# Residual rows in a ring of three buffers with the sum in place, and a new order of steps on three engines

### What does this kernel compute?

```python
def _layer(x, style, w, b, mw, mb, typ):
    s = style @ mw.T + mb
    weight = SCALE * w * s[:, None, :, None]
    demod = lax.rsqrt(jnp.sum(weight * weight, axis=(2, 3)) + EPS)
    weight = weight * demod[:, :, None, None]
    if typ == 'same':
        out = jax.vmap(_conv_same)(x, weight) + b[None, :, None]
    elif typ == 'upsample':
        out = jax.vmap(_conv_up)(x, weight.transpose(0, 2, 1, 3)) + b[None, :, None]
        out = _blur(out, 2.0 * blur_k, (1, 1))
    elif typ == 'downsample':
        xb = _blur(x, blur_k, (2, 2))
        out = jax.vmap(_conv_down)(xb, weight) + b[None, :, None]
    return out
...
logits = x_flat @ gate_w.T + expert_bias
top1 = jnp.argmax(logits, axis=-1)
one_hot = jax.nn.one_hot(top1, E, dtype=x_flat.dtype)
base_out = jnp.einsum('bth,oh->bto', x, W_up)
z = jnp.einsum('nh,erh->ner', x_flat, lora_A)
d = jnp.einsum('ner,ehr->neh', z, lora_B) * SCALE
delta = jnp.einsum('neh,ne->nh', d, one_hot)
return base_out + delta.reshape(B, T, H)
...
x = x + _L0_ffn_ref(_L0_cond_ref(x, cond_512, ...), ...)
```

### Which lines change?

The single buffer for rows of x and the two for sums become a ring of three: pair i uses block i % 3, its rows land there and the sum is written over them. The loads of the first three pairs go out as soon as the weights have left the tile, and that of the fourth once the first store is done. The last pair is stored in three pieces, one behind each sum, where before there were two. The lists of steps of ScalarE, VectorE and TensorE are put in another order; no step is added or dropped. VectorE's list (not shown in the cut diff) is changed in the same manner: among others `r_taps()` moves ahead of `edge_h_scale()`, `qr_table_lo()` ahead of `edge_u_scale()`, the pieces `ffn_lo(0, 4)` and `ffn_lo(0, 6)` behind `ffn_lo(2, 0)`, and in the last part `h_split(3, 1)` moves behind `add(1, 2)` and `add(2, 0)` ahead of `yt_out(3, 1)`.

```diff
@@ -154,7 +154,6 @@
         Y = sb("Y", [P, 2, S])
 
         rows = sb("rows", [P, 3, T])
-        OUT, XR = rows[:, 0:2, :], rows[:, 2, :]
         lb_raw = stage[0:3 * ER, 1, 0:T]
         raw_slots = [stage[:, 0, :], stage[:, 1, :]] + [
             rows[:, :, :].rearrange("p a t -> p (a t)")[:, CH // 2 * 3 * P * h:CH // 2 * 3 * P * (h + 1)] for h in range(2)] + [
@@ -179,8 +178,9 @@
 
         l_mod, l_sq, l_ends, l_lora, l_htab, l_qtab, l_vtab, l_w1, l_w3 = sems("l_mod l_sq l_ends l_lora l_htab l_qtab l_vtab l_w1 l_w3")
         l_ffn = [sem(f"l_ffn{n}") for n in range(6)]
+        xr_landed = [sem(f"xr_landed{n}") for n in range(3)]
         x0_landed = [sem(f"x0_landed{a}") for a in range(2)]
-        x_landed, xr_landed = [sem("x_landed_even"), sem("x_landed_odd")], sem("xr_landed")
+        x_landed = [sem("x_landed_even"), sem("x_landed_odd")]
         out_stored = [sem(f"out_stored{p}") for p in range(2)]
 
         pool_zeros, dve_zeros, warm_ready, ident_ready = sems("pool_zeros dve_zeros warm_ready ident_ready")
@@ -310,6 +310,9 @@
                 sp.dma_start(ffn_raw(r, CH // 2 * half, CH // 2 * (half + 1)),
                              (ffn_w0, ffn_w1, ffn_w2)[r][:, CH // 2 * half:CH // 2 * (half + 1), :]
                              ).then_inc(l_ffn[2 * r + half], 16)
+
+            def load_rows(i):
+                sp.dma_start(rows[:, i % 3, :], x_rows[i]).then_inc(xr_landed[i % 3], 16)
 
             def load_taps(layer, low, high, landed):
 
@@ -341,19 +344,23 @@
             sp.wait_ge(wt_lo[0], 4)
             sp.dma_start(lb_raw, lora_b3).then_inc(l_lora, 16)
             sp.wait_ge(wt_lo[1], 4)
-            sp.dma_start(XR, x_rows[0]).then_inc(xr_landed, 16)
+            load_rows(0)
             sp.wait_ge(xs_lo, split_upto(1, 1))
             load_x(3)
-            for i in range(1, PAIRS):
-                sp.wait_ge(added, 3 * i)
-                sp.dma_start(out_rows[i - 1], OUT[:, (i - 1) % 2, :]).then_inc(out_stored[(i - 1) % 2], 16)
-                sp.dma_start(XR, x_rows[i]).then_inc(xr_landed, 16)
-            cut = REG[2][0] - GA
-            for n, cols in ((2, slice(0, cut)), (3, slice(cut, T))):
-                sp.wait_ge(added, (PAIRS - 1) * 3 + n)
-                sp.dma_start(out_rows[PAIRS - 1][:, cols], OUT[:, (PAIRS - 1) % 2, cols]).then_inc(out_stored[(PAIRS - 1) % 2], 16)
+            load_rows(1)
+            load_rows(2)
+            for i in range(PAIRS - 1):
+                sp.wait_ge(added, 3 * (i + 1))
+                sp.dma_start(out_rows[i], rows[:, i % 3, :]).then_inc(out_stored[i % 2], 16)
+                if i == 0:
+                    sp.wait_ge(out_stored[0], 16)
+                    load_rows(3)
             last = (PAIRS - 1) % 2
-            sp.wait_ge(out_stored[last], 16 * ((PAIRS - 1) // 2 + 2))
+            for r in range(3):
+                first, end = max(REG[r][0] - GA, 0), REG[r][0] + REG[r][1] - GA
+                sp.wait_ge(added, (PAIRS - 1) * 3 + r + 1)
+                sp.dma_start(out_rows[PAIRS - 1][:, first:end], rows[:, (PAIRS - 1) % 3, first:end]).then_inc(out_stored[last], 16)
+            sp.wait_ge(out_stored[last], 16 * ((PAIRS - 1) // 2 + 3))
             sp.wait_ge(out_stored[1 - last], 16 * (PAIRS // 2))
@@ -571,85 +578,85 @@
             h_table0(1)
             square_weights()
             root()
+            edge_taps()
             t_scale0(0)
             t_scale0(1)
-            edge_taps()
             h_from_psum(0, 0)
+            qr_table_hi()
+            q_scale0(0)
+            q_scale0(1)
             split_x(1, 0)
-            q_scale0(0)
             h_columns(0, 0)
-            q_scale0(1)
-            qr_table_hi()
             scale_t(1, 0)
             scale_t(1, 1)
-            split_x(1, 1)
+            h_from_psum(0, 1)
             r_from_psum(0, 0)
             r_from_psum(0, 1)
+            h_columns(0, 1)
             ffn_hi(0, 0)
-            h_from_psum(0, 1)
...
@@ -922,13 +929,11 @@
             def add(j, r):
                 dve.wait_ge(f_psum, 3 * j + r + 1)
                 if r == 0:
-                    dve.wait_ge(xr_landed, 16 * (j + 1))
-                    if j >= 2:
-                        dve.wait_ge(out_stored[j % 2], 16 * (j // 2))
+                    dve.wait_ge(xr_landed[j % 3], 16 * (j // 3 + 1))
                 n0, n = REG[r]
                 lo = max(n0, GA)
-                nc.vector.tensor_tensor(OUT[:, j % 2, lo - GA:n0 + n - GA], fB[r][:, lo - n0:n],
-                                        XR[:, lo - GA:n0 + n - GA], ALU.add).then_inc(added, 1)
+                own = rows[:, j % 3, lo - GA:n0 + n - GA]
+                nc.vector.tensor_tensor(own, fB[r][:, lo - n0:n], own, ALU.add).then_inc(added, 1)
 
             u, u_bias = u_edge[:, 1:1 + EDGES * 4, :], u_edge[:, 10, :]
             v, v_in = v_edge[:, 1:1 + EDGES * 3, :], v_edge[:, 8:12, :]
...
@@ -1345,8 +1350,8 @@
             make_q0()
             edge_u()
             make_r0()
+            edge_v()
             conv_h(1, 0)
-            edge_v()
             make_q(1)
             edge_y()
             conv_y0(0)
@@ -1358,89 +1363,89 @@
             make_q(2)
             conv_y(1, 0)
             ffn(0, 0, 0, 6)
+            ffn(0, 1, 0, 6)
             ffn(0, 0, 6, 12)
             ffn(0, 0, 12, 18)
+            ffn(0, 1, 6, 12)
+            make_r(2)
+            ffn(0, 2, 0, 6)
+            turn_y(1, 0)
             ffn(0, 0, 18, 24)
-            ffn(0, 1, 0, 6)
-            turn_y(1, 0)
-            ffn(0, 1, 6, 12)
             ffn(0, 1, 12, 18)
...
             ffn(2, 1, 12, 18)
+            ffn(2, 2, 0, 6)
+            turn_z(2)
             ffn(2, 1, 18, 24)
             conv_y(3, 1)
-            turn_z(2)
-            ffn(2, 2, 0, 6)
+            low_rank(2, 0)
             ffn(2, 2, 6, 12)
             turn_y(3, 1)
+            low_rank(2, 1)
             ffn(2, 2, 12, 18)
-            low_rank(2, 0)
             ffn(2, 2, 18, 24)
-            low_rank(2, 1)
+            ffn(3, 1, 0, 6)
             ffn(3, 0, 0, 6)
             ffn(3, 0, 6, 12)
             ffn(3, 0, 12, 18)
             ffn(3, 0, 18, 24)
-            ffn(3, 1, 0, 6)
             low_rank(2, 2)
             ffn(3, 1, 6, 12)
             ffn(3, 1, 12, 18)
             turn_z(3)
+            ffn(3, 2, 0, 6)
             ffn(3, 1, 18, 24)
+            ffn(3, 2, 6, 12)
             low_rank(3, 0)
-            ffn(3, 2, 0, 6)
+            ffn(3, 2, 12, 18)
             low_rank(3, 1)
-            ffn(3, 2, 6, 12)
-            ffn(3, 2, 12, 18)
             ffn(3, 2, 18, 24)
             low_rank(3, 2)
```

More of the change, by code:

```diff
@@ L594, in _ @@
             scale_t(2, 0)
-            h_columns(0, 1)
             h_columns(1, 0)
             y_from_psum(0, 0)
+            split_x(1, 1)
             scale_t(2, 1)
-            ffn_hi(1, 0)
+            h_split(1, 0)
+            r_from_psum(1, 0)
             yt_out(0, 0)
-            r_from_psum(1, 0)
             y_from_psum(0, 1)
-            h_split(1, 0)
             r_from_psum(1, 1)
             r_split(1, 0)
+            ffn_hi(1, 0)
+            yt_out(0, 1)
             h_from_psum(1, 1)
-            yt_out(0, 1)
-            scale_t(3, 0)
[L609 to L614, removed]
+            ffn_hi(2, 0)
+            q_split(2, 0)
+            h_columns(1, 1)
+            q_split(2, 1)
+            ffn_hi(1, 1)
+            r_split(1, 1)
+            y_from_psum(1, 0)
+            scale_t(3, 0)
             h_split(1, 1)
-            r_split(1, 1)
             split_x(2, 0)
             split_x(2, 1)
-            ffn_hi(2, 0)
+            r_from_psum(2, 0)
+            scale_t(3, 1)
+            yt_out(1, 0)
             ffn_hi(2, 1)
-            yt_out(1, 0)
+            h_sum_out(2, 0)
             y_from_psum(1, 1)
-            r_from_psum(2, 0)
             lora_hi()
-            h_sum_out(2, 0)
             z_out(0)
+            r_from_psum(2, 1)
             h_sum_out(2, 1)
-            r_from_psum(2, 1)
             yt_out(1, 1)
@@ L631, in _ @@
             q_split(3, 1)
+            h_columns(2, 0)
             r_split(2, 0)
-            h_columns(2, 0)
             h_split(2, 0)
+            h_columns(2, 1)
             split_x(3, 0)
+            y_from_psum(2, 0)
+            r_split(2, 1)
+            h_sum_out(3, 0)
             r_from_psum(3, 0)
[L637 to L640, removed]
             h_split(2, 1)
@@ L646, in _ @@
             r_split(3, 0)
+            z_out(1)
             h_sum_out(3, 1)
+            yt_out(2, 1)
             h_split(3, 0)
-            z_out(1)
-            yt_out(2, 1)
+            r_from_psum(3, 1)
             h_columns(3, 1)
-            r_from_psum(3, 1)
             y_from_psum(3, 0)
@@ L973, in edge_y_bias @@
                 nc.vector.tensor_scalar(y_fix[:], y_fix[:], conv_b[:, 3:4], None, ALU.add).then_inc(edges_ready, 1)
+            h_table_sum()
             first_scale()
-            h_table_sum()
+            all_scales()
             h_table_lo()
```

(133 more changed lines are left out.)

### Where does the old version spend its time?

One profiled execution on the slowest core, in us unless ns is written; L12 is line 12 of the kernel. 1 busy time (PEld: TensorE's weight loads), 2 busy tenths in 40 slices (PEclk: granted clock), 3 DMA queues, 4 the chain that ended last, 5 costly groups with the idle time before them and its releaser, 6 DMA issues.

```text
span 111.2 us, 1923 instructions; the slowest of 8 cores (110.0 to 111.2 us)
## 1 busy us (share of the span) xinstructions
PE 104.0 (94%) x691; PEld 99.0 (89%) x691; DVE 84.2 (76%) x197; ACT 57.7 (52%) x107; POOL 10.8 (10%) x36
## 2 busy tenths in 40 slices
PE   4979969999999999999999999999999999999960
PEld 4868659989879999999999999999999999999950
DVE  5379999999999999999999979899869224250040
ACT  5150787999999379974564628462661032000000
POOL 6001350010023000008000002002000000000000
PEclk9999999999999999999999999999999999999999
DMA  3698889999502205600003930000000471005704
GB/s 81 106 264 148 247 230 300 322 310 314 212 25 65 77 6 172 186 18 0 0 6 139 164 75 0 3 6 0 0 0 6 169 159 49 0 0 203 146 28 189
DMA packets 5352, 12.30 MB, mean 111 GB/s; under 512 B 576, under 2 KB 2624, under 8 KB 5344
## 3 DMA queue, kind: packets, MB, share of 16 engines
q1 hardware_dynamic: 5344, 12.19, 39.3%
HBM read 10.09 MB, written 2.10 MB: 110 GB/s over the span
## 4 chain that ended last, share of the span: by engine, by line
PE 67%; DVE 7%; DMA 6%; issue 6%; ACT 6%; SPq 6%; DVEq 0%; ACTq 0%
PE f1B L1315 15%; PE f2B L1315 12%; PE f0B L1315 12%; PE yB L1286 8%; DMA X<-x_pairs 6%; PE qrB L1259 3%; PE tB L1299 3%; PE h0B L1286 2%; PE qrB L1239 2%; ACT WT L563 2%; PE h1B L1286 2%; PE qrB L1251 2%; PE h0B L1205 1%; PE h1B L1205 1%; DVE Y L890 1%
## 5 line engine op out<-in xcount | busy, mean ns | idle before, releaser
L1315 PE MATMUL f2B<-WT,YT 128*128 128x384 f32 x96 | 18.5, 340 | 0.0
L1315 PE MATMUL f1B<-WT,YT 128*128 128x384 f32 x96 | 18.3, 339 | 0.0
L1315 PEld LDWEIGHTS f1B<-WT,YT 128*128 128x128 f32 x96 | 16.5, 188 | 0.0
L1315 PEld LDWEIGHTS f2B<-WT,YT 128*128 128x128 f32 x96 | 16.5, 188 | 0.0
L1315 PE MATMUL f0B<-WT,YT 128*128 128x292 f32 x96 | 14.2, 298 | 0.0
L1315 PEld LDWEIGHTS f0B<-WT,YT 128*128 128x128 f32 x96 | 13.4, 189 | 0.0
L890 DVE SCALAR_TENSOR_TENSOR Y<-yB,d_all,mid 128x510 f32<-128x510 f32 x8 | 6.0, 746 | 5.5 <-ACT mid L544 4.6
L558 ACT ACTIVATE zT<-tB 96x128 fp32r<-96x128 f32 x4 | 1.1, 269 | 16.4 <-PE tB L1322 16.4
L1286 PE MATMUL yB<-G,RR 128*128 128x256 f32 x72 | 9.6, 282 | 0.0
L1286 PEld LDWEIGHTS yB<-G,RR 128*128 128x128 f32 x72 | 9.0, 189 | 0.0
L399 POOL COPY Y<-y_fix 128x2 f32<-128x2 f32 x8 | 3.8, 489 | 40.0 <-PE tB L1299 30.6
(11 more groups left out here) (179 smaller groups left out, 204.0 us busy)
## 6 DMA issues: line engine op xcount, KB each, us to landing
rows<-x SPq DMA_DIRECT2D x4, 512.0 KB, 6.1
X<-x_pairs SPq DMA_DIRECT2D x3, 512.0 KB, 7.0
rows<-ffn_w SPq DMA_DIRECT2D x2, 768.0 KB, 14.3
stage<-ffn_w SPq DMA_DIRECT2D x2, 768.0 KB, 13.1
out<-rows SPq DMA_DIRECT2D x3, 512.0 KB, 4.6
stage<-ffn_w SPq DMA_DIRECT2D x2, 584.0 KB, 10.3
X<-x_first SPq DMA_DIRECT2D x2, 256.0 KB, 5.3
stage<-lora_b SPq DMA_DIRECT2D x1, 384.0 KB, 3.4
```

The source lines that it names most:

```text
L1315: mm = pe.matmul(fB[r][:, 0:n], YT[:, j % 2, w, c, :], WT[:, m, c, n0:n0 + n], start=(k == 0), stop=(k == FP - 1))
```

### How long did it take before?

| | before |
|---|---|
| time, 3 runs: lowest, median, highest | 111.98, 114.14, 123.31 us |
| span of the profiled execution, slowest core | 111.2 us (cores 110.0 to 111.2) |
| TensorE matmul busy | 104.0 us (94%) |
| VectorE, ScalarE, GpSimd busy | 84.2, 57.7, 10.8 us |
| busy in the span's last 6.2 us: TensorE, VectorE | 2.42, 1.35 us |
| granted TensorE clock | 1.000 on seven cores, 0.998 on one |
| DMA queue of SyncE, share of 16 engines | 39.3% |

### What was expected?

The prediction took TensorE as full from 36 us to its last matmul, so only the parts ahead and behind could shrink: 0.5 + 0.4 = 0.9 us from 111.98, the lowest time of before, gives 111.1 us, range 109.8 to 113.3.

### Faster or slower?

New time over old: 1.0137, so slower.

Over 20 runs each, before took 113.59 us in the median (111.98 to 123.31) and after took 114.69 us (113.69 to 115.74). The ratio of after to before is 1.0137, with a 95% interval of 1.0099 to 1.0174: slower by 1.4%. (The ratio leaves disturbed runs out, the medians do not.) The profiled execution has a span of 112.3 us, against 111.2.

The account below looks back on a forecast made before the run.

Parts of the forecast that it names:

- a gain of 0.9: Whole kernel: 0.5 us behind the full TensorE stretch plus 0.4 us ahead of it, taken from 111.98 us.
- Reordering inside that stretch can at best cost nothing.: From 36 us to the last matmul: TensorE hardly idles and its work stays the same, so no gain there.
- VectorE's 19.64 busy us of 20: Up to 56 us: VectorE is nearly full, and may take back part of the 0.4 us expected at R.
- The strongest way to be slower: Full stretch: matmul groups meet data VectorE has not made, several waits of 0.3 to 0.5 us, about 114.5 us.
- The tail: Kernel end: an earlier residual load lets the last sum start 0.4 us sooner; the last store gives 0.1 us.
- 0.1 us for the store: Kernel end: the last store has no other store beside it, worth 0.1 us.
- The front: Ahead of 36 us: ScalarE scales Q before the first split of x, so R matmuls start some 0.4 us earlier.
- VectorE may take part of the gain back: Front: VectorE, busy for 19.64 of the 20 us up to 56, may reduce the 0.4 us; no size given.

Follow-up runs that it names:

- E3: Not a run: a VectorE step in the front, beside the tap sum; 0.55 us in the changed kernel, 0.16 us before.

### Why was the prediction wrong?

**The main cause.** The kernel became 1.4% slower (ratio 1.0137, 1.0099 to 1.0174), where 111.1 us, 0.9 us below the lowest time of before, was forecast. It is slower because GpSimd's one large subtraction (`lora_lo`, 2.39 us, reading two blocks of 32 x 1024 elements from SBUF) now lies over a VectorE instruction with two tensor operands in SBUF, the first `scalar_tensor_tensor` of the routing. That took 2.19 us in place of 0.22, in a stretch in which TensorE lives on what VectorE makes. With GpSimd's instruction cut from 1024 to 64 columns (the rest of that correction left out) and nothing else changed, the VectorE step took 0.22 us, the stretch from the first feed-forward matmul to the last matmul fell from 73.64 to 71.67 us (71.62 before the change), and the ratio to the kernel before was 0.9934. Practically the whole 2 us loss is this one collision. In microseconds the forecast missed the median of 114.69 by 3.6: 2.0 of it because a gain of 0.9 was a loss of 1.1 (114.69 - 113.59), and 1.6 because it started from the lowest of three times of before (111.98), while the median of 20 runs is 113.59.

**"Reordering inside that stretch can at best cost nothing."** This was said of the part from 36 us on, because TensorE was full there, and it holds as a bound on the gain. The step that failed came next: the sum gave the reordering there a cost of zero, and it cost 2.0 us. VectorE's 19.64 busy us of 20 were used only as a reason why a small gain of the front might be lost, when they say that anything that lengthens a VectorE instruction between 36 and 56 us goes to TensorE. Of the 1.97 us that the instruction took too long, TensorE showed 0.66 and 0.79 us as waits, and its weight loads were busy for 2.06 us less in those 20 us (19.96 to 17.90).

**The strongest way to be slower was right in kind, wrong in place and reason, and near in size by luck.** It said that in the new order matmuls would meet data that VectorE had not yet made, in several waits of 0.3 to 0.5 us, and gave about 114.5 us for that (114.69 measured). That is 2.5 us above a start of 111.98; what happened is one loss of 2.0 us and small gains beside it, from a median of 113.59. The place it named, the last pair's second group right behind the sum that frees its bank, shows no wait in the changed kernel. With the new lists on the old single row buffer it does show one, of 0.22 to 0.53 us on three of the eight cores, because the sum there is late for want of its row load; the ring takes this wait away. The waits stood at the first transpose of Z and ahead of a part of H, and what made VectorE late was GpSimd, which the prediction did not speak of. The page before had it at 10% busy, but an engine that is seldom busy can still be in the way: its start hangs on a ScalarE step (`lora_hi`), and ScalarE's and VectorE's lists were both put in another order, so that the subtraction started 1.6 us earlier (48.36 against 49.93) and the routing step 3.3 us later (48.59 against 45.25), and they met. With the old lists and only that ScalarE step moved three places up, three VectorE weight splits took 4.89 us in place of 2.69, and the kernel had a ratio of 1.0209.

The Trainium skill, "SBUF — State Buffer", section "Who interferes with whom", says it in these words: "A DVE instruction with two SBUF inputs contends with a GpSimd instruction that reads SBUF". The traces agree with it: the VectorE step took 2.19 us with two inputs in SBUF and GpSimd reading, and 0.22 us with GpSimd's instruction replaced by a 0.95 us memset that covers the step; instructions with their large operand in PSUM kept their usual 0.68 and 0.74 us under the subtraction in the kernel before.

**The tail: the mechanism was right, and its size holds for the slowest core alone.** The forecast was that the last residual load would leave the chain, and that the last sum would start right behind its matmul: 0.4 us, and 0.1 us for the store. The load now goes out at 69.56 us in place of 100.72, and the last sum does start 0.04 us behind its matmul, against 0.50 us before, and the end follows the last matmul by 3.08 us against 3.78. With the ring alone the ratio was 0.9947 (0.9888 to 1.0006), some 0.6 us of 113.5. But the late load held up the last sum on only two of the eight cores before; on the other six the first sum started 1.0 to 2.3 us before the last matmul ended (0.31 us on the slowest core), and the last sum already stood 0.04 us behind its matmul. The median over the cores of the time from last matmul to end went only from 3.10 to 2.94 us. The prediction had read one core, which here was the one that sets the time.

**The front: 0.4 us were forecast at the R matmuls and did not come there; about as much came further on, for another reason.** The step was that Q, scaled ahead of the first split of x, would let the R matmuls start earlier. ScalarE did scale Q sooner after the T matmuls (R starts 2.61 us behind them, against 3.28), but the T matmuls themselves waited 0.61 us for T. The edge taps had been moved ahead of the scaling of T, which moved GpSimd's two blur instructions onto VectorE's tap sum and E3 (0.75 and 0.55 us in place of 0.35 and 0.16). On the slowest core R started 4.11 us after the first edge product, against 4.10 before; the medians of the cores are 4.08 and 4.04. With ScalarE's copy of the edge taps put back behind the scaling of T it was 3.55. So the expected size was about right for that one move, and a second move took it away, by the same kind of collision. The prediction had said that VectorE may take part of the gain back; up to the start of R it took all of it. But from the start of R to the first feed-forward matmul, with the same number of matmuls, the changed kernel took 19.3 to 19.5 us on the eight cores, where the kernel before took 19.8 to 19.9, and so did the ring with the old lists. Over both parts that is 0.45 us won (23.90 to 23.45), which the prediction had not seen. No run takes the moves of that part apart, so which of them gave it stays open. The put-back edge taps kept only 0.2 us of their 0.5 up to the first feed-forward matmul (23.2 us).

**Without the main collision the new lists gain little.** With GpSimd's large instruction cut short the changed kernel had a ratio of 0.9934, and the ring alone, in the old lists, 0.9947; their intervals overlap almost wholly, so the times do not tell them apart. In the traces the way from the first edge product to the first feed-forward matmul is 23.5 us in the first and 23.8 in the second, but the core spans of all their runs (ten each) have medians of 109.8 and 110.0 us, against 110.0 in the kernel before and 111.9 in the changed one. A gain of 0.2 to 0.4 us by the new lists is thus likely, and not shown in the time.

### What carries over to other kernels?

When steps of ScalarE or VectorE are reordered, follow what starts on GpSimd as a result, and lay its long instructions that read SBUF beside VectorE work that has its large operand in PSUM; a single 2.4 us instruction on an engine that is 10% busy decided the sign of this change. Where one engine's list feeds a full TensorE and is itself 98% busy, look first in the trace after for the instruction of that engine whose maximum is far from its median: here 2187 ns against 225 ns in the routing step. And read a wait at the end of the kernel on all cores, since a late transfer may cost only the slowest of them something.

### What was unexpected of the hardware?

- A VectorE instruction on four elements per partition took 2.18 to 2.22 us on every core when it fell under GpSimd's 2.39 us subtraction, and ended at most 0.03 us behind it. It is shown as busy, not as idle, so that VectorE's share of busy time hides it.
- The subtraction did not lengthen VectorE's reduction directly ahead (`lg_max`, one SBUF operand, 0.16 us at 48.40, inside GpSimd's instruction), nor, in the kernel before, the instructions with their large operand in PSUM (0.42 to 0.74 us).
- A GpSimd memset of 32 x 1024 elements (0.95 us), laid over the same VectorE step, cost it nothing (0.22 us).
- With the ring in the old lists, some 1.5 MB of row loads and 0.5 MB of x went out in a burst from 41 us on, and the traffic from 36 to 56 us rose from 67 to 123 GB/s. No VectorE instruction of that window became longer by more than 0.01 us.
